# Second stage of a two-tower kernel: one turn per tile against two loops with scores on TensorE

### What is the reference?

```python
sr = enc(er_W1, er_b1, er_g1, er_be1, er_W2, er_b2)      # [B, 4, 512]
si = enc(ei_W1, ei_b1, ei_g1, ei_be1, ei_W2, ei_b2)
qr, kr, vr = (heads(sr @ W.T + b) for W, b in ...)       # and qi, ki, vi from si
ar = einsum('bhnd,bhmd->bhnm', qr, kr) + einsum('bhnd,bhmd->bhnm', qi, ki)
ai = einsum('bhnd,bhmd->bhnm', qi, kr) - einsum('bhnd,bhmd->bhnm', qr, ki)
w = softmax(sqrt(ar**2 + ai**2 + 1e-8) * HD**-0.5)
attn_r = (w @ vr) @ Wo_r.T + bo_r                        # and attn_i
R = einsum('bnd,ned->bne', attn_r, int_Wr) - einsum('bnd,ned->bne', attn_i, int_Wi)
I = einsum('bnd,ned->bne', attn_r, int_Wi) + einsum('bnd,ned->bne', attn_i, int_Wr)
f = cos(arctan2(Ii*Rj - Ri*Ij, Ri*Rj + Ii*Ij)) * strength
sup_r, sup_i = einsum('bijd,bjd->bd', f, R), einsum('bijd,bjd->bd', f, I)
# both divided by their common norm
amp = sqrt((sup_r @ Mr.T - sup_i @ Mi.T)**2 + (sup_r @ Mi.T + sup_i @ Mr.T)**2)
z = gelu(ln(amp @ post_W.T + post_b))
y = relu(relu([z, x] @ W_top1 + b_top1) @ W_top2 + b_top2) @ W_top3
```

### What does the change do?

The second stage becomes two loops over the eight tiles. The first (attention) computes q and k with the features on the partitions, copies them on ScalarE into an order of 32 rows x 4 vectors, multiplies each such group of q with k on TensorE in float32, and keeps the wanted diagonal on VectorE with a mask and a sum over 32 columns; v and the weighted sum of v stay as they were. The attended vectors are transposed, split into high and low parts and stored to HBM. The second loop (blend) loads them, computes the output projection in three split products, and the interference from three float32 products (real, imaginary, and sums of both) in place of four, the sums of weights and of activations and the final differences being VectorE's. In turn i it has the superposition of tile i-1 and the tail of tile i-2 between these. All loops are unrolled. The scale and shift of the last layer norm move into ScalarE's GELU. Of the first stage only the placing of buffers and the early loads for stage two change. The lines below are the new ones of `mix`, cut to its core; the removed ones stand in the kernel above.

```diff
...
+        def fill_bank(f):
+            return bank[f % 3]
+        def score_bank(f):
+            return bank[3 + f % 4]
...
+            def evacuate(t, ft, idx):
+                f = FILLS * t + 4 * ft + idx
+                act.wait_ge(S["proj_done"], f + 1)
+                if SCORES * t + 4 * ft:
+                    act.wait_ge(S["score_done"], SCORES * t + 4 * ft)
+                src = fill_bank(f)
+                def put(dst, rows_out, rows_in, bias, scale=1.0):
+                    return act.activation(dst[rows_out, :].rearrange("p (g n b) -> p g n b", g=N, n=N),
+                                          src[rows_in, :].rearrange("p (n g b) -> p g n b", n=N, g=N),
+                                          ACT.Identity, bias=bias[rows_in, ft:ft + 1], scale=scale)
+                if idx == 0:
+                    put(q_st[:, 1, :], low, low, cols[:, BQ_I, :])
+                    put(q_st[:, 0, :], high, high, cols[:, BQ_I, :]).then_inc(S["proj_free"], 1)
+                if idx == 1:
+                    put(k_st[:, 1, 0, :], low, low, cols[:, BK_I, :])
+                    put(k_st[:, 0, 0, :], high, high, cols[:, BK_I, :])
+                    put(k_st[:, 0, 1, :], low, high, neg, -1.0)
+                    put(k_st[:, 1, 1, :], high, low, neg, -1.0).then_inc(S["proj_free"], 1)
+                if idx == 2:
+                    put(q_st[:, 0, :], low, low, cols[:, BQ_R, :])
+                    put(q_st[:, 1, :], high, high, cols[:, BQ_R, :]).then_inc(S["proj_free"], 1)
+                if idx == 3:
+                    put(k_st[:, 0, 0, :], low, low, cols[:, BK_R, :])
+                    put(k_st[:, 1, 0, :], high, high, cols[:, BK_R, :])
+                    put(k_st[:, 0, 1, :], high, low, cols[:, BK_R, :])
+                    put(k_st[:, 1, 1, :], low, high, cols[:, BK_R, :]).then_inc(S["proj_free"], 1)
...
+            for t in range(NT):
+                for ft in range(DT):
+                    for idx in range(4):
+                        evacuate(t, ft, idx)
+                        if t == 0 and ft == 0:
+                            split_wo(idx)
+                        if t and ft >= 2:
+                            turned(t - 1, 4 * (ft - 2) + idx)
+                for idx in range(8):
+                    evacuate_v(t, idx)
+                    if idx == 4:
+                        softmax_root(t)
+                        softmax_exp(t)
...
+            def interference(i, n):
+                g = N * i + n
+                act.wait_ge(S["int_a"], g + 1)
+                if g >= 2:
+                    act.wait_ge(S["ri_ready"], g - 1)
...
+            for i in range(NT + 2):
+                inter, over, tail = i < NT, 1 <= i <= NT, i >= 2
                 if tail:
                     sup_transpose(i - 2)
+                if over:
+                    squares(i - 1)
                 if tail:
                     tail_squares(i - 2)
+                if over:
+                    unit_vectors(i - 1)
                 if tail:
                     tail_amplitude(i - 2)
                 if inter:
+                    projection(i, 0)
                 if tail:
                     tail_amp_t(i - 2)
+                if inter:
+                    projection(i, 1)
+                if tail:
                     tail_post(i - 2)
                 if inter:
+                    interference(i, 0)
                 if tail:
                     tail_z_t(i - 2)
                 if inter:
+                    interference(i, 1)
+                if tail:
                     tail_h1_t(i - 2)
                     tail_top2(i - 2)
+                if over:
+                    scale_sup(i - 1)
                 if inter:
+                    interference(i, 2)
+                    interference(i, 3)
...
+            def extract(t, ft):
+                for pair in range(2):
                     made = []
...
+            for t in range(NT):
+                if t:
+                    attend(t - 1, 0)
+                else:
+                    for h in range(4):
+                        lo_wo(h)
+                extract(t, 0)
+                if t:
+                    turned(t - 1, 0)
+                extract(t, 1)
+                if t:
+                    for k in range(1, 5):
+                        turned(t - 1, k)
+                extract(t, 2)
+                if t:
+                    for k in range(5, 8):
+                        turned(t - 1, k)
+                extract(t, 3)
+                softmax(t)
+                attend(t, 1)
+            attend(NT - 1, 0)
...
+            def sums(i):
+                for mt in range(DT):
+                    dve.wait_ge(S["a_ready"], 8 * i + DT + mt + 1)
+                    dve.tensor_tensor(a_t[:, 2, mt, :], a_t[:, 0, mt, :], a_t[:, 1, mt, :], ALU.add)\
+                       .then_inc(S["as_ready"], 1)
...
+            def weight_sum(i, n):
+                g = N * i + n
+                at = [ring_at(i, "int", n, j) for j in range(2)]
+                for slot, value in at:
+                    dve.wait_ge(ring_loaded[slot], value)
+                if g >= 2:
+                    dve.wait_ge(S["int_c"], g - 1)
+                dve.tensor_tensor(ws[n % 2][:, :], ring_f[:, at[0][0], :], ring_f[:, at[1][0], :], ALU.add)\
+                   .then_inc(S["ws_ready"], 1)
...
+            def interference(i, n):
+                g = N * i + n
+                re, im = ri_sb[:, i % 2, 0, n, :], ri_sb[:, i % 2, 1, n, :]
+                both = bank[2 * (n % 2)][:, :]
+                dve.wait_ge(S["rr_ready"], g + 1)
+                dve.wait_ge(S["int_c"], g + 1)
+                a = c.step(dve.tensor_tensor(im, bank[2 * (n % 2) + 1][:, :], rr[:, n % 2, :], ALU.subtract))
+                dve.wait_ge(S["int_done"], g + 1)
+                c.step(dve.tensor_tensor(re, rr[:, n % 2, :], both, ALU.subtract))
+                c.wait(a)
+                dve.tensor_tensor(im, im, both, ALU.subtract).then_inc(S["ri_ready"], 1)
...
+            for i in range(NT + 2):
+                inter, over, tail = i < NT, 1 <= i <= NT, i >= 2
+                def hook(k, i=i, inter=inter, tail=tail):
+                    if k == 0 and tail:
+                        tail_stage(i - 2, 0)
+                    if k == 1:
+                        if tail:
+                            tail_stage(i - 2, 1)
+                        if inter:
+                            sums(i)
+                            weight_sum(i, 0)
+                            weight_sum(i, 1)
+                    if k == 2:
+                        if inter:
+                            mixed(i, 0)
+                        if tail:
+                            tail_stage(i - 2, 2)
+                if over:
+                    superposition(i - 1, hook)
+                else:
+                    for k in (-1, 0, 1, 2):
+                        hook(k)
+                if inter:
+                    weight_sum(i, 2)
+                    mixed(i, 1)
                 if tail:
                     tail_stage(i - 2, 3)
                 if inter:
...
+            def project(t, ft, idx):
+                f = FILLS * t + 4 * ft + idx
+                enc, proj = 1 - idx // 2, idx % 2
+                if t == 0 and proj == 0:
+                    pe.wait_ge(qk_loaded[2 * ft + enc], 16)
+                if f >= 3:
+                    pe.wait_ge(S["proj_free"], f - 2)
+                w = w_qk[:, 2 * ft + enc, :].rearrange("p (j q k c) -> p j q k c", j=2, q=2, k=DT).bitcast(F32R)
+                out = fill_bank(f)[:, :].rearrange("p (n b) -> p n b", n=N)
+                for kt in range(DT):
+                    slot, there = piece(t, enc, kt // 2)
+                    if ft == 0 and proj == 0 and kt % 2 == 0:
+                        pe.wait_ge(s_loaded[slot], there)
+                    x = s_in[:, slot, :].rearrange("p (n j e b) -> p n j e b", n=N, j=2, e=2).bitcast(F32R)
+                    for j, (a_, b_) in enumerate(THREE):
+                        mm = pe.matmul(out, w[:, a_, proj, kt, :], x[:, :, b_, kt % 2, :],
+                                       start=kt + j == 0, stop=kt == DT - 1 and j == 2)
+                mm.then_inc(S["proj_done"], 1)
...
+            def scores(t, ft):
+                pe.wait_ge(S["proj_free"], FILLS * t + 4 * ft + 4)
+                for g in range(N):
+                    f = SCORES * t + 4 * ft + g
+                    if f >= 4:
+                        pe.wait_ge(S["score_free"], f - 3)
+                    out = score_bank(f)[:, :].rearrange("p (h k c) -> p h k c", h=2, k=2)
+                    for h in range(2):
+                        mm = pe.matmul(out[:, h], q_st[:, h, g * P:(g + 1) * P], k_st[:, h, :, g * P:(g + 1) * P],
+                                       start=True, stop=True)
+                    mm.then_inc(S["score_done"], 1)
...
+            def turn(t, k):
+                part, ft = o_part(k)
+                g = TURNED * t + k
```

(246 more changed lines are left out.)

963 lines of the change are left out of this document (361 added, 602 removed).

### Where does the old version spend its time?

The page is one execution under the profiler, slowest core; times in us unless marked ns, Lnnn a source line. Parts: engine busy times, 40 slices in busy tenths (PEclk is TensorE's granted clock), DMA queues, the critical chain, the costliest instruction groups (busy, mean ns, idle before and its releaser), DMA issues.

```text
span 3224.6 us, 32094 instructions
## 1 busy us (share of the span) xinstructions
PE 2990.0 (93%) x11248; PEld 2112.7 (66%) x11248; DVE 2111.1 (65%) x2226; ACT 1021.5 (32%) x1586; POOL 174.4 (5%) x81
## 2 busy tenths in 40 slices
PE   8999999999999999999659999999899999989876
PEld 7878878888888888787545554647455474645432
DVE  4455543465335544443099898998979899898743
ACT  3334333444234432532112333223232232321331
POOL 0000000000000000000400010102001020200000
PEclk9999999999999999999779999999999999999986
DMA  4222245423442244388353535637254363634231
GB/s 157 98 84 91 98 142 167 140 102 107 137 149 92 93 139 146 122 283 295 126 195 116 209 142 180 227 114 261 104 216 171 137 250 117 243 118 176 96 110 49
DMA packets 154064, 483.66 MB, mean 150 GB/s; under 512 B 10896, under 2 KB 76560, under 8 KB 107792
## 3 DMA queue, kind: packets, MB, share of 16 engines
q1 hardware_dynamic: 84240, 447.08, 39.3%
q10 hardware_dynamic: 68736, 35.66, 3.7%
q0 software_dynamic: 1024, 0.07, 0.1%
HBM read 434.53 MB, written 48.24 MB: 150 GB/s over the span
## 4 chain that ended last, share of the span: by engine, by line
PE 27%; DVE 17%; ACT 5%; issue 3%; another core or an unknown queue 0%; DMA 0%; ACTq 0%; DVEq 0%; SPq 0%
PE bank L1345 22%; PE bank L1380 4%; DVE work L1077 2%; DVE pb L1081 2%; DVE work L1134 1%; DVE work L1223 1%; DVE work L1227 1%; DVE work L1229 1%; DVE pb L1242 1%; ACT work L945 1%; DVE pb L1224 1%; DVE work L1138 1%; PE bank L1338 1%; DVE work L1246 1%; PE bank L1456 1%
## 5 line engine op out<-in xcount | busy, mean ns | idle before, releaser
L424 DVE TENSOR_TENSOR w_lo<-w_raw,w_hi 128x512 fp32r<-128x512 f32 x544 | 371.3, 690 | 753.8 <-ACT w_hi L287 752.8
L1380 PE MATMUL bank<-w_qkv,s_in 128*128 128x512 f32 x2304 | 546.1, 398 | 71.2 <-ACT q_sb L861 41.9
L1380 PEld LDWEIGHTS bank<-w_qkv,s_in 128*128 128x128 f32 x2304 | 440.8, 192 | 176.4 <-issue 75.8
L287 ACT CAST w_hi<-w_raw 128x512 fp32r<-128x512 f32 x544 | 331.6, 617 | 418.5 <-PE bank L566 250.5
L566 PE MATMUL bank<-x_hi,w_hi 128*128 128x512 f32 x1024 | 402.3, 393 | 14.6 <-DVE w_lo L424 14.6
L566 PE MATMUL bank<-h_hi,w_hi 128*128 128x512 f32 x1024 | 402.4, 393 | 7.8 <-DVE w_lo L424 3.7
L566 PE MATMUL bank<-x_lo,w_hi 128*128 128x512 f32 x1024 | 400.7, 391 | 0.0
L566 PE MATMUL bank<-x_hi,w_lo 128*128 128x512 f32 x1024 | 400.7, 391 | 0.0
L566 PE MATMUL bank<-h_lo,w_hi 128*128 128x512 f32 x1024 | 399.3, 390 | 0.0
L566 PE MATMUL bank<-h_hi,w_lo 128*128 128x512 f32 x1024 | 399.1, 390 | 0.0
L1345 PE MATMUL bank<-w,a_t 128*128 128x512 f32 x768 | 338.8, 593 | 11.7 <-ACT a_t L931 5.9
(11 more groups left out here) (172 smaller groups left out, 3017.8 us busy)
## 6 DMA issues: line engine op xcount, KB each, us to landing
w<-ws SPq DMA_DIRECT2D x112, 1024.0 KB, 4.8
w_qkv<-wqkv SPq DMA_DIRECT2D x96, 1024.0 KB, 7.2
s_in<-s SPq DMA_DIRECT2D x48, 1024.0 KB, 5.4
w_raw<-w1r SPq DMA_DIRECT2D x32, 1024.0 KB, 4.8
w_raw<-w1i SPq DMA_DIRECT2D x32, 1024.0 KB, 4.8
w_raw<-w2r SPq DMA_DIRECT2D x32, 1024.0 KB, 5.5
s<-stage ACTq DMA_DIRECT2D x128, 256.0 KB, 4.5
w_raw<-w2i SPq DMA_DIRECT2D x32, 1024.0 KB, 5.6
```

What stands on the lines that cost most here:

```text
L287: act.copy(w_hi[:, q, :], w_raw[:, slot, q * QC:(q + 1) * QC]).then_inc(wh_ready, 1)
L424: dve.tensor_tensor(w_lo[:, q, :], w_raw[:, slot, q * QC:(q + 1) * QC], w_hi[:, q, :], ALU.subtract).then_inc(wl_ready, 1)
L1380: mm = pe.matmul(bank[first_bank + n][:, :], s_half[:, n, a_, kt, :], w[:, b_, kt, :], start=half + kt + j == 0, stop=half + kt == 2 and j ...
```

### How long did it take before?

| | us |
|---|---|
| median of 3 runs | 3203.46 (3201.97 to 3212.76) |
| the profiled execution, its span | 3224.6 |
| TensorE busy (matmul) | 2990.0 (93%) |
| VectorE busy | 2111.1 (65%) |
| ScalarE busy | 1021.5 (32%) |
| stage two, about 1530 to 3224.6 | 1695 |

### Did it help?

Change in run time: +3.3%.

The changed kernel took 3309.93 us (median of 4 runs, 3309.04 to 3312.03) against 3202.72 of the kernel before beside it: a ratio of 1.0329, 95% interval 1.0314 to 1.0344, so 3.3% slower. In the profiled executions the spans are 3307.3 and 3224.6 us. The traces therefore explain 82.7 of the 107.2 us: the profiled execution of before is 21 us longer than its timed ones, that of after is not. In the executions of the kernel before that were timed later beside the experiments, the spans are 3197 to 3206 us at a granted TensorE clock of 0.970 to 0.972, against 3224.6 at 0.966 here: one longer execution was profiled. Which stretch of it was longer is not shown, as there is no other trace of that kernel.

A forecast was written before the change was run, and what follows sets the result against it. The prediction took TensorE, with VectorE close behind, to bound stage two. Loops at 92 to 97 and 107 to 120 us, a first turn of 85 and 190 at the end gave some 1770, 75 more: 3275 us, 3180 to 3345.

The forecast's parts named there:

- TensorE work hardly shrinks: Stage two, per tile: interference minus 14 us, output projection minus 5, new scores plus 14; net minus 5, about 40 in all.
- The scores: Attention loop: the new scores, 32 float32 matmuls of half width, add 14 us of TensorE work per tile.
- VectorE's relief: Stage two: VectorE loses 72 us per tile, gains some 22 and 20; frees the path only if the engines still overlap.
- The attention loop: First loop: TensorE has about 87 us per tile, but late softmax and spilling weighted sums make it 92 to 97.
- The blend turn: Second loop: TensorE has about 95 us per tile, but VectorE's chain goes round through it, making 107 to 120 per turn.
- the sums of weights on the chain: Blend loop: VectorE's sums of weights, 2.3 us each, lie in its chain between superposition and interference.
- The end: Last two turns of the blend loop: 190 us, as little runs beside the latency chain.
- a first turn of 85: Blend loop: its first turn was put at 85 us in the stage's sum.
- The rival: Both loops stay packed at 87 and 107 us, time about 3155; strongest way to be faster, faster given 0.24.

### Why was the prediction right, and where its terms were off?

The changed kernel took 3309.9 us where 3275 was predicted, with 3180 to 3345 as range and slower as the likely direction.

**The main cause.** The kernel is slower because TensorE waits more, not because it has more to do. Per tile it is busy for 182.1 us before and 181.7 after; it waits 11.3 before and 29.8 after. Split into two loops, each loop has a round through VectorE and ScalarE that the products of other tiles fill only in part. That these waits come from the order in the engines' lists was shown by changing the order at three places, without changing any instruction (on ScalarE the softmax earlier, and the unit vectors ahead of the measurement's squares; on VectorE the sum of those squares ahead of its work on the unit vectors): the changed kernel then took 3191.1 us, 118.8 less, against 3204.8 of the kernel before. That the split itself opens the waits is read from the timelines and was not tested apart.

**"TensorE work hardly shrinks" held.** Predicted was 5 us less per tile; the busy time per tile fell by 0.4. The scores took 16.6 us per tile where 14 were predicted, and some matmuls behind waits ran at a lower granted clock: eight records of one layer took 5.85 us behind the 9.3 us wait, eight of the same shape 3.70 later in the same turn. (The prediction took a tile of the kernel before as about 199 us; the trace has 193.4, of which TensorE is busy 182.1. The 199 does not enter its sum.) With two of the three split products of one half of the output projection left out (7.3 us per turn), the time did not change, 3310.5 us: that work lies before a wait, which grew from 9.26 to 16.46 us.

**VectorE's relief came to nothing, as predicted.** Some 30 us less per tile were predicted (72 off for the score products and sums, 22 and 20 on for masks and interference); it has 40 less (176 to 136), and the time rose: in the chain of a blend turn what VectorE does stands in series with TensorE's work.

**The attention loop was sized too small.** Estimated were 92 to 97 us per tile, measured 99.0. The reason named was right: the softmax comes late, the weighted sums of v run into the next tile, and TensorE waits 4.9 us for a bank of scores. ScalarE took the softmax's root only behind the fifth copy of v, and VectorE idled 9.8 us for it. With the root behind the second copy the tile took 91.8 us and the kernel 3250.0.

**The blend turn was right: 107 to 120 estimated, 112.5 measured.** The chain named (squares and unit vectors on ScalarE, then superposition, sums of weights and interference, and back to the squares) is the one in the trace, but it is longer on ScalarE than it was told: the unit vectors wait behind the squares of the measurement, for which ScalarE stands idle 9.7 us. With the unit vectors first the kernel took 3261.4 us. The Trainium skill, "PSUM — Partial Sum Buffer", section "Engine vs sequencer instructions", calls the queues of ScalarE and VectorE strictly first in, first out; the trace agrees, VectorE having written the unit vectors' input at 2739.5 us and ScalarE starting on them at 2745.3, after the squares. TensorE's longest wait, 9.3 us per turn for the amplitude, was not the price of the turn: with the amplitude early enough that the wait was 0.6, the turn got 3.4 us shorter only, and TensorE waited 8.8 us for the sums of weights where it had been 3.9.

**Three products for four paid in part with VectorE's time.** The prediction put the sums of weights on the chain. Without them and their waits (and with the same number of matmuls) the kernel took 3274.7 us, 35.3 less, or 4.4 per turn: two sums of 2.2 to 2.3 us.

**The end was sized too large, and the sum is not that of its terms.** For the last two turns 190 us were predicted; they took 129 (from 3178.7, the end of the last turn's interference, to 3307.3). Eight tiles at 92 to 97, a first turn of 85, seven at 107 to 120 and 190 for the end add up to 1760 to 1891 us, in the middle 1826; the 1770 that was forecast lies at the lower edge of it, and nothing in the prediction says why. Measured are 807 for the attention loop (eight tiles and 15 us at its start), 79 for the first turn, 90 for the second, which as yet has no tail, 674 for six full turns and 129 for the end: 1778.7. The attention loop, 51 above the middle of its estimate, and the end, 61 too large, are the mis-sized terms. That 1778.7 lies so near to 1770 is luck in part. The rest of the miss, to 3309.9, is that the prediction added the stage's difference to the timed 3203, while the profiled execution of before was 21 us longer than its timed ones.

**The rival, a time near 3155 with loops packed at 87 and 107 us,** did not come about as the kernel was ordered: they took 99.0 and 112.5. (With the 190 us for the end these loops would give a stage of 1720 and not the 1647 that 3155 stands for.) With the order changed at three places the loops take 91.9 and 103.5 us and the kernel 3191.1, so it was a matter of order, and the chance of 0.24 for faster was for a case that exists close by.

### What carries over to other kernels?

When a change shortens the work of one engine, write down the round that one turn makes through all engines, in program order, before counting busy time: here 40 us less of VectorE and equal work on TensorE came out 3.3% slower. In a loop over several tiles at once, one tile's products can fill the waits of another; after splitting it, look first for an instruction that stands in an engine's list behind one whose input comes later. Here three such places were worth 118.8 us, more than the whole loss of 107.2. To tell whether a wait matters, remove it alone and see where it turns up again.

### What was not expected of the hardware?

The price of a wait is more than the wait. In the blend turn TensorE's granted clock was 1.00 (2.4 GHz) in a stretch before the wait for the amplitude, and 0.65 and 0.59 in the wait and in the stretch behind it. These are means over time at 2.4 GHz and time at 1.2:

```profile
2711.00:2730.00 19.00, 18.31 (x48) 1.00 0.45 167
2755.00:2764.30 9.30, 0.08 (x1) 0.65 0.86 349
2764.30:2773.00 8.70, 6.99 (x13) 0.59 0.27 111
```

(Columns: stretch, length, TensorE busy, granted clock, share of the DMA engines, GB/s.) Eight records behind it took 5.85 us, against 3.70 for eight of the same shape later in the turn. In the attention loop the 16 records of scores took 5.71 us behind a wait of 4.85 us and 3.62 elsewhere in the tile; with the wait gone TensorE was busy for 2.3 us less per tile. The Trainium skill, "TensorE: Matmul & The Clock Gate", section "HAM oscillation — how this bites in real kernels", tells of a kernel in which the waits for data between bursts of matmuls let the clock fall again, so that each burst starts cold. Both loops here agree, with about 2 us for each of these two waits.
